# Result banks in two pairs, four front chunks ahead, weights on another DMA queue, one rounding pass moved from VectorE to GpSimd

## The edit

The banks `VB` go: `OB` becomes two pairs, used by tiles in turn, and the output transposes and the product with `Wv` use the pair of their own tile. Four front chunks are issued ahead instead of three. The output transposes follow the first second chunk, the two halves of the product the second and the third. For the last tile the remaining front chunks come two at a time, and its last second chunk finishes one half of the columns after the other, each with its own store. The sum of the two bias rows moves from before the first eviction to the end of tile 0's score evictions. The loads of the rounded weights move from SyncE's queue to GpSimd's, and the residual rows' loads and stores are reordered on SyncE's. The first of the three rounding passes is issued on GpSimd, two pieces ahead of VectorE's other two.

```diff
-            FB, OB, VB = pb[0:4], pb[4:6], pb[6:8]
+            FB, OB = pb[0:4], [pb[4:6], pb[6:8]]
...
 @blk.sync
-                        if i == 16:
-                            e.wait_ge(p_sp[0], 16 * 32)
-                            e.wait_ge(p_sp[1], 16 * 32)
-                            for c in range(7):
-                                e.wait_ge(p_pv, 8 * 15 + c + 1)
-                                e.dma_start(out=w2s[c], in_=w2q_d[c]).then_inc(p_w2[c], 16)
...
+                        for c in range(8):
+                            transpose(i, c)
...
+                        if 2 <= i < 16:
+                            e.wait_ge(p_st[i % 2], 16 * (i // 2))
+                            load_x(i)
...
+                    for h in range(2):
+                        e.wait_ge(p_od, 31 + h)
+                        e.dma_start(out=out_d[15 * 128:16 * 128, h * 512:(h + 1) * 512],
+                                    in_=xr[1][:, h * 512:(h + 1) * 512]).then_inc(p_st[1], 16)
...
 @blk.gpsimd
+                    def round_piece(k):
+                        u = 72 + k
+                        e.wait_ge(p_ws[u % 4], 16 * (u // 4 + 1))
+                        e.tensor_scalar(out=wst[u % 4], in0=wst[u % 4], scalar1=stc(SW + (k >= 32)), scalar2=MAGIC32,
+                                        op0=ALU.mult, op1=ALU.add).then_inc(p_q1, 1)
+
+                    e.wait_ge(p_mw, 2)
+                    round_piece(0)
+                    round_piece(1)
                     for k in range(64):
-                        if k + 4 < 64:
-                            e.wait_ge(p_q2, k + 1)
+                        if k + 2 < 64:
+                            round_piece(k + 2)
+                        e.wait_ge(p_q2, k + 1)
+                        if k < 60:
                             stage(72 + k + 4)
...
+                    def load_w1(c):
+                        e.wait_ge(p_f, 8 * 15 + c + 1)
+                        e.dma_start(out=w1s[c], in_=w1q_d[c]).then_inc(p_w1[c], 16)
+                        e.dma_start(out=b1s[c], in_=d["b1_bc"][:, c * 512:(c + 1) * 512]).then_inc(p_w1[c], 16)
+
+                    def load_w2(c):
+                        e.wait_ge(p_pv, 8 * 15 + c + 1)
+                        e.dma_start(out=w2s[c], in_=w2q_d[c]).then_inc(p_w2[c], 16)
...
+                        if f == 0:
+                            for c in range(8):
+                                load_w1(c)
+                        if f == 1:
+                            for c in range(8):
+                                load_w2(c)
...
 @blk.tensor
-                        if c == 0 and 1 <= t <= 16:
-                            e.wait_ge(p_oa, 2 * t)
+                        if c == 0 and 2 <= t <= 17:
+                            e.wait_ge(p_wev, 2 * (t - 1))
...
                         if i + 1 < 32:
-                            front(i + 1, 1)
-                        if 1 <= i <= 16:
-                            out_transposes(i - 1)
-                        if i + 1 < 32:
-                            front(i + 1, 2)
-                        if 1 <= i <= 16:
-                            if i == 6:
-                                e.wait_ge(p_mw, 1)
-                            out_product(i - 1)
+                            for c in range(1, 4):
+                                front(i + 1, c)
                         for c in range(8):
                             if i >= 0:
                                 second(i, c)
-                            if c + 3 < 8 and i + 1 < 32:
-                                front(i + 1, c + 3)
+                            if 1 <= i <= 16:
+                                if c == 0:
+                                    out_transposes(i - 1)
+                                if 1 <= c <= 2:
+                                    out_product(i - 1, c - 1)
+                            if i == 30:
+                                if c < 2:
+                                    front(31, 2 * c + 4)
+                                    front(31, 2 * c + 5)
+                            elif c < 4 and i + 1 < 32:
+                                front(i + 1, c + 4)
 @blk.vector
                     def quantize(k):
                         u = 72 + k
-                        e.wait_ge(p_ws[u % 4], 16 * (u // 4 + 1))
-                        e.tensor_scalar(out=wst[u % 4], in0=wst[u % 4], scalar1=stc(SW + (k >= 32)), scalar2=MAGIC32,
-                                        op0=ALU.mult, op1=ALU.add).then_inc(p_q1, 1)
                         e.wait_ge(p_q1, k + 1)
...
-                    e.wait_ge(p_bb, 32)
-                    e.tensor_tensor(out=bb[:], in0=bb[:], in1=xr[0][:], op=ALU.add).then_inc(p_bbs, 1)
...
                                     row_max(i + 1)
+                                    if i == -1:
+                                        e.wait_ge(p_bb, 32)
+                                        e.tensor_tensor(out=bb[:], in0=bb[:], in1=xr[0][:], op=ALU.add).then_inc(p_bbs, 1)
```

More of the change, by code:

```diff
@@ L506, in build_nc @@
             p_od = sem("p_ffn_out_made")
+            p_fin = sem("p_last_half_done")
             p_mag = sem("p_magic_set")
@@ L547, in _ @@
                     load_x(1)
-                    e.wait_ge(p_bbs, 1)
-                    load_x(0)
-                    for i in range(33):
+                    for i in range(32):
                         if i + 2 < 16:
@@ L554, in _ @@
                             e.dma_start(out=tin[t % 2][:], in_=q_d[t]).then_inc(p_in[t % 2], 16)
-                        if i == 16:
-                            e.wait_ge(p_sp[0], 16 * 32)
-                            e.wait_ge(p_sp[1], 16 * 32)
-                            for c in range(7):
-                                e.wait_ge(p_pv, 8 * 15 + c + 1)
-                                e.dma_start(out=w2s[c], in_=w2q_d[c]).then_inc(p_w2[c], 16)
[L561 to L567, removed]
+                        for c in range(8):
+                            transpose(i, c)
+                        if i == 0:
+                            e.wait_ge(p_bbs, 1)
+                            load_x(0)
+                        if 2 <= i < 16:
+                            e.wait_ge(p_st[i % 2], 16 * (i // 2))
+                            load_x(i)
+                        if i >= 16:
+                            j = i - 16
+                            e.wait_ge(p_st[j % 2], 16 * (8 + j // 2))
+                            e.dma_start(out=xr[j % 2][:], in_=part_d[j * 128:(j + 1) * 128, :]).then_inc(p_x[j % 2], 16)
                         if 16 <= i + 2 < 32:
@@ L575, in _ @@
                                     in_=xqb[t % 2][:, h * 512:(h + 1) * 512]).then_inc(p_in[t % 2], 16)
-                        if 17 <= i:
+                        if i >= 17:
                             j = i - 17
@@ L579, in _ @@
                             e.dma_start(out=out_d[j * 128:(j + 1) * 128, :], in_=xr[j % 2][:]).then_inc(p_st[j % 2], 16)
[L580 to L586, removed]
                         if 1 <= i <= 16:
@@ L590, in _ @@
                             e.dma_start(out=part_d[t * 128:(t + 1) * 128, :], in_=xr[t % 2][:]).then_inc(p_st[t % 2], 16)
[L591 to L599, removed]
+                    for h in range(2):
+                        e.wait_ge(p_od, 31 + h)
+                        e.dma_start(out=out_d[15 * 128:16 * 128, h * 512:(h + 1) * 512],
+                                    in_=xr[1][:, h * 512:(h + 1) * 512]).then_inc(p_st[1], 16)
                     e.wait_ge(p_st[0], 16 * 16)
-                    e.wait_ge(p_st[1], 16 * 16)
+                    e.wait_ge(p_st[1], 16 * 17)
                 @blk.gpsimd
@@ L623, in _, with load_row @@
                         stage(8 + k + 4)
+                    def load_row(f):
+                        e.dma_start(out=l2[f % 2], in_=d["x_keys"][f * 128:(f + 1) * 128, :]).then_inc(p_l2[f % 2], 16)
+                    def round_piece(k):
[3 more added lines that the diff above has]
+                                        op0=ALU.mult, op1=ALU.add).then_inc(p_q1, 1)
@@ L624, in _ @@
+                    e.wait_ge(p_mw, 2)
+                    round_piece(0)
+                    round_piece(1)
                     for k in range(64):
-                        if k + 4 < 64:
-                            e.wait_ge(p_q2, k + 1)
+                        if k + 2 < 64:
+                            round_piece(k + 2)
+                        e.wait_ge(p_q2, k + 1)
+                        if k < 60:
                             stage(72 + k + 4)
+                        if k == 60:
+                            e.dma_start(out=gamma, in_=d["gamma_bc"]).then_inc(p_gb, 16)
+                        if k == 61:
+                            e.dma_start(out=beta, in_=d["beta_bc"]).then_inc(p_gb, 16)
+                        if k >= 62:
+                            load_row(k - 62)
@@ L638, in _ @@
+                    def load_w2(c):
```

(104 more changed lines are left out.)

## The program it belongs to

```python
def attn(h, Wq, bq, Wk, bk, Wv, bv):          # h: (4, 4096, 1024)
    q, k, v = h @ Wq.T + bq, h @ Wk.T + bk, h @ Wv.T + bv
    q = q * t + rotate_every_two(q) * t       # t: table of sines and cosines
    k = k * t + rotate_every_two(k) * t
    probs = softmax(einsum('bsh,bth->bst', q, k) / sqrt(512))
    return einsum('bst,bth->bsh', probs, v)

def act_quant(x):
    scale = 127.0 / clip(max(abs(x), axis=-1), EPS, None)
    return clip(round(x * scale), -128.0, 127.0), scale

def weight_quant(w):
    scale = 1.0 / clip(mean(abs(w)), EPS, None)
    return clip(round(w * scale), -1.0, 1.0), scale

def qlinear(x, w, b):
    (xq, sx), (wq, sw) = act_quant(x), weight_quant(w)
    return einsum('bsd,hd->bsh', xq, wq) / (sx * sw) + b

def ffn(x, w1, b1, w2, b2, gamma, beta):       # w1: (4096, 1024), w2: (1024, 4096)
    h = gelu(qlinear(layernorm(x, gamma, beta), w1, b1))
    return qlinear(h, w2, b2)

xn = layernorm(x)
out = x + attn(xn, ...) + ffn(xn, ...)
```

## The kernel as it stood

| | |
|---|---|
| time, median of 3 runs | 1223.71 us (1221.69 to 1227.06) |
| profiled execution: its time, its span | 1224.23 us, 1222.7 us |
| spans of the eight cores | 1206.3 to 1222.7 us |
| busy: TensorE, VectorE, ScalarE, GpSimd | 94%, 60%, 35%, 20% |
| chain that ended last | TensorE 60%, DMA 11%, of it `stg<-w_c` 9% |
| 336 to 372 us: TensorE busy, DMA share | 31.86 of 36 us, 1.06 |
| 372 to 490 us: TensorE busy, DMA share | 112.26 of 118 us, 1.00 |
| 490 to 672 us: TensorE busy, VectorE busy, DMA share | 177.53 of 182 us, 138.22 us, 0.93 |
| 710 to 1180 us: TensorE busy, DMA share | 456.03 of 470 us, 0.48 |
| the last tile's second chunks | start at 1202.59 us after a wait of 2.53 us, take 15.66 us |
| the last VectorE pair and the last store | 1218.36 us for 1.41 us, issued at 1219.84 us |

### Its profile

How to read it: one execution, slowest core, us unless ns; L and a number is a source line. 1 busy time by engine, 2 the same in 40 slices (tenths; PEclk the granted TensorE clock), 3 DMA queues, 4 the chain that set the end, 5 groups by cost and what they waited for, 6 DMA issues and landing times.

```text
span 1222.7 us, 18389 instructions; the slowest of 8 cores (1206.3 to 1222.7 us)
## 1 busy us (share of the span) xinstructions
PE 1152.0 (94%) x5506; PEld 527.3 (43%) x5506; DVE 734.9 (60%) x1398; ACT 426.1 (35%) x715; POOL 238.5 (20%) x298
## 2 busy tenths in 40 slices
PE   4999999798998989999999996899999999999997
PEld 2444544243443434444444442344444444444443
DVE  3586653234444467777777734576666667777652
ACT  2234350234423432222222132444444455444432
POOL 2300000401221122323222211111111112211100
PEclk9999999799998999999999998999999999999999
DMA  9966432939999999999898676734454334544342
GB/s 265 332 196 188 165 87 63 282 71 258 284 278 239 192 294 224 236 232 236 240 237 241 167 201 196 215 87 104 112 131 103 96 99 100 103 105 104 83 108 87
DMA packets 210386, 215.19 MB, mean 176 GB/s; under 512 B 163824, under 2 KB 163824, under 8 KB 210288
## 3 DMA queue, kind: packets, MB, share of 16 engines
q1 hardware_dynamic: 183600, 120.15, 39.7%
q0 software_dynamic: 26688, 93.86, 26.9%
HBM read 146.84 MB, written 29.36 MB: 144 GB/s over the span
## 4 chain that ended last, share of the span: by engine, by line
PE 60%; DMA 11%; issue 4%; DVE 3%; ACT 3%; SPq 1%; DVEq 0%; ACTq 0%; POOL 0%; POOLq 0%
PE pb L677 29%; PE pb L661 27%; DMA stg<-w_c 9%; PE pb L698 3%; ACT pr L945 1%; DMA pt<-pr 1%; DMA partial<-xr 1%; DVE fb L765 1%; DMA xr<-b_bc 1%; ACT stg L974 1%; DVE wsum L830 1%; ACT ob L955 0%; DVE stg L840 0%; DVE obT L909 0%; SPq L586 0%
## 5 line engine op out<-in xcount | busy, mean ns | idle before, releaser
L677 PE MATMUL pb<-big,pt 128*128 128x512 bf16 (+1 forms) x2048 | 477.6, 382 | 15.4 <-DMA pt<-pr 15.4
L661 PE MATMUL pb<-big,tin 128*128 128x512 bf16 (+1 forms) x2048 | 483.4, 384 | 5.3 <-DVE fb L765 4.2
L677 PEld LDWEIGHTS pb<-big,pt 128*128 128x128 bf16 x2048 | 201.3, 98 | 261.0 <-issue 22.7
L661 PEld LDWEIGHTS pb<-big,tin 128*128 128x128 bf16 x2048 | 201.6, 99 | 249.6 <-issue 17.2
L945 ACT ACTIVATE pr<-fb,st 128x512 bf16<-128x512 f32 x128 | 90.8, 714 | 238.5 <-DVE st L773 238.1
L788 DVE SCALAR_TENSOR_TENSOR fb<-pb,st,big 128x512 f32<-128x512 f32 x128 | 95.6, 747 | 127.4 <-PE pb L661 120.2
L765 DVE TENSOR_SCALAR_CACHE_REDUCE fb<-pb 128x512 f32<-128x512 f32 x128 | 87.7, 688 | 111.3 <-PE pb L661 103.2
L966 ACT ACTIVATE fb<-fb 128x512 f32<-128x512 f32 x128 | 80.3, 628 | 207.1 <-DVE fb L788 207.1
L607 POOL DMA_DIRECT2D stg<-w_c x128 | 69.0, 540 | 317.0 <-DVE stg L840 141.1
L282 PE MATMUL pb<-xnT,wk 128*128 128x512 bf16 x512 | 115.6, 384 | 2.5 <-ACT xnT L415 2.5
L961 ACT ACTIVATE pr<-fb,st 128x512 f16<-128x512 f32 x128 | 95.1, 805 | 28.1 <-DVE st L810 28.1
(11 more groups left out here) (74 smaller groups left out, 675.3 us busy)
## 6 DMA issues: line engine op xcount, KB each, us to landing
stg<-w_c POOLq DMA_DIRECT2D x128, 512.0 KB, 5.9
x<-x_keys SPq DMA_DIRECT2D x32, 512.0 KB, 8.2
tab<-rope_c SPq DMA_DIRECT2D x32, 256.0 KB, 4.4
xr<-x_keys SPq DMA_DIRECT2D x16, 512.0 KB, 6.4
partial<-xr SPq DMA_DIRECT2D x16, 512.0 KB, 5.3
stg<-x_keys POOLq DMA_DIRECT2D x16, 512.0 KB, 4.6
xr<-partial SPq DMA_DIRECT2D x16, 512.0 KB, 4.7
out<-xr SPq DMA_DIRECT2D x16, 512.0 KB, 4.1
```

The costliest lines, as they stand in the source:

```text
L661: mm = e.matmul(FB[k % 4][:], tin[t % 2][:, j * 128:(j + 1) * 128], (big0[:, c * 4096 + j * 512:c * 4096 + (j + 1) * 512] if t < 16 else w ...
L677: mm = e.matmul(OB[h][:], pt[:, c * 512 + s * 128:c * 512 + (s + 1) * 128], (big1[:, c * 4096 + s * 1024 + h * 512:c * 4096 + s * 1024 + ( ...
```

## Forecast, written ahead of the run

TensorE, busy 94% of the span, was taken as the bound. Start 6, change to feed-forward 12, end 4 and attention tiles 7 us sum to 29 us won, so 1195 us, range 1180 to 1216 us.

## On the chip

The edit saved 1.4% of the run time.

The changed kernel takes 1206.18 us (median of 4, 1205.98 to 1213.11); the kernel before, timed beside it, 1225.38 us. The ratio is 0.9861, 95% interval 0.9817 to 0.9905: 19 us less, where 29 were forecast. The profiled execution took 1213.11 us, its span 1211.6 us (cores: 1184.6 to 1211.6). Times of executions in which some cores ran at a clearly lower granted clock are left out, unless it is said; some later kernels had only two others.

What follows compares the result with a forecast made beforehand.

Steps and rivals of the forecast that it cites:

- Only TensorE's waits can be won; VectorE's work counts only where it ends one: Whole kernel: TensorE's remaining waits, 40.4 us in four groups, can be won; instructions moved on VectorE count only by ending one.
- The start, 6 us: Before tile 0: moving the bias-row sum frees 4.2 us of first-eviction wait; the fourth chunk ahead covers about 1.7 us.
- The change from attention to feed-forward, 12 us: Last attention tiles: 12 of 13.9 us won, from waits of 7.6 us for transposes and 6.3 us for transposed attention output.
- The end, 4 us: End of the kernel: 4 us won, from the last wait of 2.5 us, earlier last front chunks and the split last chunk.
- Attention tiles, 7 us won: Attention tiles: remaining waits of 6.1 + 8.4 us for transposes and transposed output should mostly go; 7 us counted.
- The same room: Attention tiles: the output transposes' about 7 us more room should also remove most of the remaining 6.1 + 8.4 us.
- the wait for the weight total, where the prediction expected a loss: Attention tiles: weight-sum loads fill the DMA engines, so what is won may return as this wait; no separate size given.
- The way to slower: rounding on GpSimd at 2.35 us or more: Rounding, 64 pieces: at 4.8 us a piece VectorE's evictions wait about 51 us, ending near 1246 us; chance of slower 0.09.

## Looking back

### Why the direction was right and the gain a third smaller than forecast

The change made the kernel 19 us faster (1225.4 to 1206.2 us), and the main cause is the order of SyncE's queue, which no longer holds transposes up behind residual stores and weight loads: with the weight loads and the residual rows both back in their old order there, and all else as changed, the kernel took 1226.1 us, 0.9989 (0.9935 to 1.0043) of the kernel before. The traces also show that VectorE's first eviction no longer waits for a bias row and that the last tile's wait is gone. The gain fell short because tiles 6 to 13 lost 7 us, with a longer wait for VectorE's copy of the transposed output.

- *Only TensorE's waits can be won; VectorE's work counts only where it ends one.* This held for VectorE: with nothing but the rounding pass moved, the ratio to the kernel before was 1.0026 (0.9993 to 1.006), although VectorE lost a pass of 0.75 us for each of 64 pieces. But the waits were not all: in the mean of the cores TensorE's waits fell from 63.5 to 50.8 us in the profiles, 12.7 us, and the spans by 17.5. TensorE's granted clock stood at the lower of its two levels (1.2 of 2.4 GHz) for 34.4 us of the span before and for 22.8 after, most of it gone in tiles 14 to 16 (12.8 to 4.3 us), where waits went too; the prediction did not count that.
- *The start, 6 us.* Tile 0's second chunks began 4.2 us earlier with one more front chunk (1.7 us) done: 6 us. The 9.57 us in which VectorE waited for a bias row ahead of its first eviction are gone. This is read from the traces; no run put the sum of the bias rows back.
- *The change from attention to feed-forward, 12 us.* Tiles 14 to 16 won 13.9 us, at equal work. The size was right, and so was one half of the cause: TensorE's wait for the transposed output fell from some 6 to 0.3 us there in the mean of the cores. It stayed at 0.3 with SyncE's old order back, and 7 of the 13.9 us stayed won. The cause given for the other half was not right: "the transposes, which are queued behind the second weights". The 7.65 us came before tile 15, ahead of the second weights. SyncE stood there for a residual store to land, a store issued behind sixteen loads for the first weights, and the transposes stood behind that wait. The weights alone back on SyncE cost 3 us in that stretch and nothing measurable in the time. The residual order alone back put the cores at an undisturbed clock some 9 us later (means of six cores in two executions). It makes SyncE wait in fourteen of the sixteen attention tiles: 99.5 us before, none after. So the residual order, which the prediction did not weigh, costs by itself, and most together with the weight loads ahead of the stores. The Trainium skill, in "DMA: Bandwidth & Descriptors", section "Anatomy of one DMA — SWDGE (gpsimd) path", says that a semaphore wait happens on the issuing sequencer before dispatch, not in the DMA engines; the 99.5 us, which stand on SyncE itself, agree. What stays open: with both put back the mean core lost 17 us over the executions, and tiles 14 to 16 of the one that was profiled show 7 of them; that one was the fastest of its six and the profiled one of the changed kernel the slowest of its four, and no profile shows where the other 10 arise.
- *The end, 4 us.* It gave 5.3 us at equal work, by the traces; the wait of 2.5 us is gone.
- *Attention tiles, 7 us won.* This step failed. "The same room" was counted for TensorE only. VectorE runs in order, and its copy moved to chunk 3, behind three rounded pieces and the residual sum, so in tiles 6 to 13 the product waited for it 8 to 15 us on each core (6 before), and the stretch grew by 7.0 us. Where the rounding runs is not the cause: with the pass back on VectorE the stretch took 265.7 us, with the change 266.5. Moving the copy up one chunk took it to 256.0 us and the time to 1194.1 us. That this is close to the forecast of 1195 us is in part luck, as other terms were off too. Tiles 0 to 5, where the weight sums keep the DMA engines full, won nothing in the profiled execution: TensorE's wait for ScalarE's output went (6.8 us in the mean of the cores), and its wait for the transposes rose from 5.9 to 12.3 us; the wait for the weight total, where the prediction expected a loss, fell from 2.5 to 1.9. But they took 201.9 us there, and 196.6 us with the rounding pass back on VectorE and 197.3 us with GpSimd's store moved ahead of its rounding, which both leave these tiles as they are; so some 5 us may have been won after all.
- *The way to slower: rounding on GpSimd at 2.35 us or more.* It took 1.17 us. Contention came, on VectorE's side: its third pass grew from 0.69 to between 0.96 and 1.04 us, back to 0.69 with the rounding back on VectorE, and its waits for stores on the slowest core grew from 14 to 41 us. It found slack, and with the copy in chunk 2 it still does.

### What to carry to other kernels

A wait for a landing belongs behind everything on its queue that others wait for: look first for waits of the queue's own engine, since in TensorE's table they appear as slow transposes. When a product is given more room, count the room on the engine that feeds it, in that engine's order of instructions; one chunk of order was worth about 12 us here. Work taken off VectorE, which had slack, was worth nothing here, and brought contention.

### What the runs showed of the hardware

GpSimd's one-input 128x1024 pass took 1.17 us in the changed kernel, its two-input multiply 2.38 us. A VectorE pass can be held for as long as a GpSimd instruction: in the kernel before the f16 to bf16 pass takes 0.29 us, but two of them took 2.64 us beside a GpSimd add (timeline, tile 16), and the copy `obT` and TensorE's wait of 3.96 us came right behind.

```profile
775.86 0.29 DVE L816 TENSOR_SCALAR pr<-pr 128x512 bf16<-128x512 f16 x1 [0.41 <-ACT pr L961]
...
782.10 2.35 POOL L643 TENSOR_TENSOR stg<-stg 128x1024 f32<-128x1024 f32 x1
...
782.15 2.64 DVE L816 TENSOR_SCALAR pr<-pr 128x512 bf16<-128x512 f16 x2
...
785.54 5.30 PE L698 MATMUL pb<-wv,obT 128*128 128x512 bf16 x16 [3.96 <-DVE obT L909]
```

The Trainium skill, in "SBUF — State Buffer", section "SBUF: two separate sides", calls the port pair that GpSimd shares with VectorE (for VectorE instructions in a two-port mode or with two SBUF inputs) an exclusive lock, held for a whole instruction. These rows agree, though they do not show in which mode the pass ran.

A wait of TensorE can cost more than its length. In tiles 6 to 13 of the changed kernel the slowest core waited 13.7 us for the copy. Its granted clock fell to the lower level (1.2 GHz) during or just behind the waits of 2.93, 2.82 and 3.90 us and stayed at the higher one (2.4 GHz) through the shorter ones, of at most 1.47 us. Its matmuls of the product took 414 ns in the mean, and TensorE was busy for 259.4 us there. On core 1, with 8.7 us of such waits and the clock at the higher level throughout, they took 379 ns, and TensorE was busy for 253.3 us with the same work.
